# Where a small matmul batch stands in the seven-product strides: after the fourth matmul of a phase, or after the eighth

## The chip, the cores and the metric

The kernel runs on one Trainium2 chip, on all 8 of its cores. Each core takes 2048 tokens of one of four sequences (core = 2 x sequence + half) and also reads the first half of the sequence to carry the attention state into the second. The time is device time in microseconds of the slowest core. The kernel before took 1460.01 us, the median of 3 runs (1458.9 to 1462.82).

## The reference

```python
# x: (4, 4096, 1024) f32
x = x + layernorm(attn(layernorm(x)))        # linear attention on random features, 16 heads of 64
x = x + layernorm(ffn(layernorm(x)))

def ffn(x):                                  # 64 rails of width 16, 4 heads, each widened by 4
    xr = x.reshape(b, t, 64, 16)
    y = einsum('btri,hrij->bthrj', xr, rail_maker)
    z = einsum('bthrj,hrkj->bthrk', y, rail_up_proj)
    h = gelu(z.reshape(b, t, 16384))
    return h @ w_cproj.T                     # 16384 -> 1024
```

The change lies in `ffn` alone, in the order in which TensorE works on `z` and on `h @ w_cproj.T`.

## The kernel before

The program is written out by hand, one function for each engine; each engine works through its own list in order, and semaphores tie the lists together. The attention and both layernorms of the first half of the layer come first, for about 540 us. Then comes the FFN.

**Tiling of the FFN.** The 16384 hidden columns are cut into 16 groups of 1024, the 2048 tokens into 4 blocks of 512. A pair (group, block) is a **stride**; there are 64, in the order of the table `STR`. The two small matrices of a rail were multiplied into one at the start (`railsM`), so that `z` is one matmul per 128 columns with only 32 rows of contraction. `rails_batch(k)` (L944 to L969) makes half of a stride's `z`: four matmuls of 32 rows, each in its own quarter of the array's rows, into `psZ`, which takes all of it. Batches 2st and 2st+1 belong to stride st. ScalarE (`gelu`, L1794 to L1807) waits for the batch (`p_ra`), turns `psZ` into `h` with two Gelu instructions (L1804, L1806) and reports it (`a_ge`).

**The seven products.** In 51 strides (`SEVEN`: groups 2 to 14 but for the first stride of group 2) the 512 x 1024 by 1024 x 1024 product is done with seven products of half-size blocks in place of eight (a Strassen-Winograd scheme). Each is a **phase** of eight matmuls, `product(st, i, 0)` for 128 tokens of each half and `product(st, i, 1)` for the next 128, four matmuls of 128 x 512 each (L999 to L1039). The phases run P1, P5, P2, P4, P7, P6, P3 (i = 0 to 6). They alternate between the two halves of `psB`. Before its first matmul a phase waits on `v_oa` until VectorE has gathered the phase before the last, and on what else it reads: P1 on the weights' two DMAs and `a_ge`, P5 on the sums of `h` (`v_S`) and of weights (`g_t`), P2 on `a_ge`, P4 on `g_t`, P7 on `v_S` and `g_t`, P6 and P3 on `v_S`. `product(st, i, 1)` waits for nothing; its last matmul reports the phase (`p_cp`).

VectorE adds each phase into the f32 output `oacc` (`gather`, L1558 to L1563), and between gathers builds the sums of parts of `h`: `hsum3` after gather 0, `hsum2` after gather 1, `hsum4` after gather 2, and `hsum1` of the next stride between gathers 5 and 6. GpSimd builds the sums of weights a group ahead (`wsums`), each step paced by a count of `p_cp`, and issues the weight loads.

The other 13 strides (`c_proj`) have four phases of sixteen matmuls; the batches stand there between the two halves of the second and the fourth. The change does not touch them.

In a seven-product stride the batches of the next stride stand in phases 1 and 4:

```python
for i in range(7):
    product(st, i, 0)
    if i in (1, 4):
        rails_batch(2 * st + 2 + i // 4)
    product(st, i, 1)
```

Of the kernel before, what the change touches and what calls it, by code (L numbers as in the profile page):

```python
# [204 lines left out]
def build_nc():  # L205
# [29 lines left out]
    with es:  # L235
# [148 lines left out]
        def tensor_program(t):  # L384
# [559 lines left out]
            def rails_batch(k):  # L944

                st, b = k // 2, k % 2
                grp, tb = STR[st]
                c0 = grp * 8 + b * 4
                ps = psZ
                if k == 0:  # L950

                    ps = psB
                    t.wait_ge(S["dlt"], 16 * 4)
                    t.wait_ge(S["v_A"], 4 * NC)
                    t.wait_ge(S["a_S"], 1 + 2 * NC - 1)
                    t.wait_ge(S["v_ks"], NC + 2 * NC - 1)
                    t.wait_ge(S["a_fq"], 4 * NC)
                elif k == 1:

                    t.wait_ge(S["v_ctx"], 6 * NC)  # L960
                    t.wait_ge(S["v_tc"], 2 * NC)
                    t.wait_ge(S["a_o"], 4 * NC)
                else:
                    t.wait_ge(S["a_ge"], k)
                t.wait_ge(S["a_tl"], n["tl"])
                for rg in range(4):
                    m = t.matmul(ps[:, rg * 512:(rg + 1) * 512],  # L967
                                 railsM[rg * 32:(rg + 1) * 32, (c0 // 4) * 128:(c0 // 4) * 128 + 128],
                                 AP(l3[tb], rg * 32 * 4096 + ((c0 // 4) % 8) * 128,  # L969
                                    [[4096, 32], [1024, 4], [1, 128]]),  # L970
                                 start=True, stop=True, tile_position=(rg * 32, 0))
                m.then_inc(S["p_ra"], 1)
                n["ra"] += 1

            def late_tl(k):
                t.wait_ge(S["a_ge"], n["ra"])
                t.wait_ge(S["v_lt"], k + 1)
                turn(0, lnt[k % 2]).then_inc(S["p_tl"], 1)
                n["tl"] = k + 1

            def c_proj(st, tt, halves=(0, 1)):
                grp = STR[st][0]
                ph = BASE[st] + tt
                if ph >= 2:
                    t.wait_ge(S["v_oa"], ph - 1)
                for cc in range(4 * halves[0], 4 * halves[-1] + 4):
                    if tt == 0 and cc % 4 == 0:
                        t.wait_ge(S["dwc%d%d" % (grp % 2, cc // 4)], 16 * (grp // 2 + 1))
                        t.wait_ge(S["a_ge"], 2 * st + cc // 4 + 1)
                    for oh in range(2):  # L990
                        c = (ph % 2) * 1024 + oh * 512
                        m = t.matmul(psB[:, c:c + 512],  # L992
                                     hb[st % 3][:, cc * 512 + tt * 128:cc * 512 + tt * 128 + 128],
                                     wcb[grp % 2][:, cc * 1024 + oh * 512:cc * 1024 + oh * 512 + 512],
                                     start=(cc == 0), stop=(cc == 7))
                if halves[-1]:
                    m.then_inc(S["p_cp"], 1)

            def product(st, i, p):  # L999

                grp, u = STR[st][0], NSEVEN[st]
                h, w, q = hb[st % 3], wcb[grp % 2], grp % 2
                ph, P = BASE[st] + i, PHASES[i]
                if p == 0:
                    t.wait_ge(S["v_oa"], ph - 1)
                    if P == "P1":
                        for hf in range(2):
                            t.wait_ge(S["dwc%d%d" % (grp % 2, hf)], 16 * (grp // 2 + 1))
                        t.wait_ge(S["a_ge"], 2 * st + 1)
                    elif P == "P5":  # L1010
                        t.wait_ge(S["v_S"], 4 * u + 1)
                        t.wait_ge(S["g_t"], 16 * (grp - 2) + 4)
                    elif P == "P2":
                        t.wait_ge(S["a_ge"], 2 * st + 2)
                    elif P == "P4":
                        t.wait_ge(S["g_t"], 16 * (grp - 2) + 12)
                    elif P == "P7":
                        t.wait_ge(S["v_S"], 4 * u + 2)
                        t.wait_ge(S["g_t"], 16 * (grp - 2) + 16)
                    elif P == "P6":  # L1020
                        t.wait_ge(S["v_S"], 4 * u + 3)
                    else:
                        t.wait_ge(S["v_S"], 4 * u + 4)
                c = (ph % 2) * 1024 + p * 512
                for rg in range(4):
                    ha, hc = rg * 512 + p * 128, rg * 256 + p * 128
                    lhs = {"P1": h[:, ha:ha + 128], "P2": h[:, 2048 + ha:2048 + ha + 128],
                           "P4": h[:, 2304 + ha:2304 + ha + 128], "P5": hs1[:, hc:hc + 128],
                           "P6": hs2[:, hc:hc + 128], "P7": hs3[:, hc:hc + 128],
                           "P3": hs4[:, hc:hc + 128]}[P]  # L1030
                    wa, wt = rg * 1024, rg * 512
                    rhs = {"P1": w[:, wa:wa + 512], "P2": w[:, 4096 + wa:4096 + wa + 512],
                           "P3": w[:, 4608 + wa:4608 + wa + 512], "P7": w[:, wa + 512:wa + 1024],
                           "P5": t1[q][:, wt:wt + 512], "P6": t2[q][:, wt:wt + 512],
                           "P4": t4[q][:, wt:wt + 512]}[P]
                    m = t.matmul(psB[:, c:c + 512], lhs, rhs,  # L1036
                                 start=(rg == 0 and P in ("P1", "P5", "P6", "P7")), stop=(rg == 3),
                                 skip_group_check=True)
                if p:  # L1039
                    m.then_inc(S["p_cp"], 1)  # L1040
# [16 lines left out]
            for st in range(NSTR):  # L1057
                if SEVEN[st]:
                    for i in range(7):
                        product(st, i, 0)  # L1060
                        if i in (1, 4):
                            rails_batch(2 * st + 2 + i // 4)
                        product(st, i, 1)
                    continue
                for tt in range(2 if st == 0 else 0, 4):
                    T = 4 * st + tt
                    if tt % 2 == 0:
                        c_proj(st, tt)

                        if T // 2 - 1 < NT - NA:  # L1070
                            late_tl(NA + T // 2 - 1)
                    else:
                        c_proj(st, tt, (0,))
                        if T // 2 + 2 < 2 * NSTR:
                            rails_batch(T // 2 + 2)
                        c_proj(st, tt, (1,))
# [1176 lines left out]
        with nc.Block() as blk:  # L2253
            blk.tensor(tensor_program)
            blk.vector(vector_program)
            blk.scalar(scalar_program)
            blk.sync(sync_program)
            blk.gpsimd(gpsimd_program)
# [97 lines left out]
```

## Time and profile before

| | |
|---|---|
| median of 3 runs | 1460.01 us (1458.9 to 1462.82) |
| profiled execution, its own time | 1462.74 us |
| its span on the slowest core (core 0) | 1461.2 us |
| spans of the 8 cores | 1449.6 to 1461.2 us |
| mean granted TensorE clock of the 8 cores | 0.987 to 0.993 of full speed |
| instructions | 27881 |

The profile is of core 0. A busy share is the time in which an engine works on an instruction; matmuls are pipelined, so one record of 379 ns stands for a matmul of which the next can start 215 ns later, and starts, not ends, are what to compare on TensorE. The FFN runs from 541.8 us of the span to its end; the stretch of 44 seven-product strides that follow each other evenly (groups 3 to 13) runs from 733.65 to 1320.20.

### The profile page before, as it was taken

How to read it: one execution, taken by the hardware profiler on the slowest of the kernel's cores; microseconds unless marked ns; L12 is line 12 of the kernel's file. 1: busy time of each engine (PE TensorE's matmuls, PEld its weight loads, DVE VectorE, ACT ScalarE, POOL GpSimd, SP SyncE). 2: the span in 40 equal slices, each digit the busy share in tenths (PEclk: the TensorE clock that was granted, in tenths of full speed). 3: DMA queues.
4: the chain of work that ended last, by engine and by line, in shares of the span. 5: the costliest groups of instructions: out<-in, count | busy, mean ns of one | idle time of the engine just before them, and what ended most of it. 6: DMA issues, size and time to landing. Idle time of an engine off the chain costs nothing.

```text
span 1461.2 us, 27881 instructions; the slowest of 8 cores (1449.6 to 1461.2 us)
## 1 busy us (share of the span) xinstructions
PE 1374.9 (94%) x9456; PEld 697.2 (48%) x9456; DVE 1080.1 (74%) x1534; ACT 682.6 (47%) x1059; POOL 342.3 (23%) x323
## 2 busy tenths in 40 slices
PE   4899999999999979999899999999999999998996
PEld 3566776666666534444333333333333333333332
DVE  5466657887777766735888888888888878885887
ACT  2677787777777744532222322232323232322446
POOL 2000000000000101105523532532432442340333
PEclk9999999999999989999999999999999999998998
DMA  8942212332232664403333033033023113215334
GB/s 152 185 107 60 59 30 74 103 105 73 87 110 73 107 185 178 159 1 58 58 59 59 1 59 58 1 59 58 13 46 58 26 33 59 33 26 116 105 126 173
DMA packets 46584, 114.31 MB, mean 78 GB/s; under 512 B 4177, under 2 KB 8401, under 8 KB 46417
## 3 DMA queue, kind: packets, MB, share of 16 engines
q0 software_dynamic: 31440, 69.51, 24.7%
q1 hardware_dynamic: 15010, 43.02, 9.0%
q8 instruction: 83, 1.36, 0.4%
q14 instruction: 51, 0.42, 0.1%
HBM read 129.59 MB, written 26.21 MB: 107 GB/s over the span
## 4 chain that ended last, share of the span: by engine, by line
PE 73%; DVE 7%; ACT 5%; issue 4%; DMA 4%; DVEq 4%; ACTq 2%; POOL 0%; SPq 0%; POOLq 0%
PE psB L1036 41%; PE psP L437 9%; PE psB L992 6%; PE psP L479 4%; PE psP L618 3%; DMA wc<-wcT 3%; PE psZ L967 2%; DVE oacc L1563 1%; DVEq L1083 1%; PE psPt L409 1%; DVE oacc L1531 1%; ACT eK L1725 1%; ACT sK L1726 1%; DVE st L1081 1%; DMA xt<-x_own 1%
## 5 line engine op out<-in xcount | busy, mean ns | idle before, releaser
L1563 DVE TENSOR_TENSOR oacc<-oacc,psB 128x1024 f32<-128x1024 f32 x357 | 435.0, 1219 | 120.1 <-PE psB L1036 118.8
L1804 ACT ACTIVATE h<-psZ 128x1024 bf16<-128x1024 f32 x127 | 130.0, 1023 | 555.2 <-PE psZ L967 555.1
L992 PE MATMUL psB<-wc,h 128*128 128x512 bf16 x832 | 193.1, 387 | 13.4 <-DMA wc<-wcT 6.5
L1036 PE MATMUL psB<-wc,hs 128*128 128x512 bf16 x816 | 201.3, 379 | 1.4 <-DVE oacc L1563 1.3
L1036 PE MATMUL psB<-wc,h 128*128 128x512 bf16 x816 | 192.6, 379 | 4.9 <-DVE oacc L1563 1.7
L992 PEld LDWEIGHTS psB<-wc,h 128*128 128x128 bf16 x832 | 79.2, 99 | 116.2 <-issue 32.5
L437 PE MATMUL psP<-xT,wk_bf 128*128 128x256 bf16 x1024 | 128.3, 278 | 5.5 <-DMA wk_bf<-wqkvT 3.4
L479 PE MATMUL psP<-wv_bf,xT 128*128 128x512 bf16 x512 | 130.1, 379 | 0.6 <-DVE ctx L1206 0.6
L1036 PEld LDWEIGHTS psB<-wc,h 128*128 128x128 bf16 x816 | 76.2, 97 | 112.6 <-issue 27.9
L1806 ACT ACTIVATE h<-psZ 128x1024 bf16<-128x1024 f32 x127 | 129.3, 1018 | 0.0
L1036 PEld LDWEIGHTS psB<-wc,hs 128*128 128x128 bf16 x816 | 68.5, 97 | 110.9 <-issue 49.7
L1036 PE MATMUL psB<-t_even,hs 128*128 128x512 bf16 x432 | 106.7, 379 | 4.9 <-DVE oacc L1563 3.1
L437 PEld LDWEIGHTS psP<-xT,wk_bf 128*128 128x128 bf16 x1024 | 99.8, 100 | 22.2 <-issue 7.1
L1036 PE MATMUL psB<-t_odd,hs 128*128 128x512 bf16 x384 | 94.9, 380 | 0.0
L1623 DVE TENSOR_TENSOR oacc<-oacc,psB 128x1024 f32<-128x1024 f32 x32 | 38.9, 1216 | 46.7 <-PE psB L992 46.4
L618 PE MATMUL psP<-wout_bf,ctxT 128*128 128x512 bf16 x256 | 67.1, 386 | 3.5 <-ACT ao L1763 1.5
L2234 POOL TENSOR_TENSOR wc<-wc 128x512 bf16<-128x512 bf16 x52 | 62.3, 1203 | 32.7 <-PE psB L1036 32.7
L437 PE MATMUL psP<-xT,wq_bf 128*128 128x256 bf16 x512 | 63.9, 273 | 5.9 <-ACT zQ L1662 4.7
L1662 ACT ACTIVATE zK<-psP,bqkv_sb 128x256 bf16<-128x256 f32 x128 | 52.8, 470 | 31.2 <-PE psP L437 27.9
L1036 PEld LDWEIGHTS psB<-t_even,hs 128*128 128x128 bf16 x432 | 39.1, 97 | 58.0 <-issue 19.5
L2223 POOL TENSOR_TENSOR t_even<-wc 128x512 bf16<-128x512 bf16 x28 | 33.9, 1215 | 130.6 <-PE psB L1036 115.7
L479 PEld LDWEIGHTS psP<-wv_bf,xT 128*128 128x128 bf16 x512 | 45.4, 98 | 39.5 <-issue 1.4
(187 smaller groups left out, 2003.5 us busy)
## 6 DMA issues: line engine op xcount, KB each, us to landing
wc<-wcT POOLq DMA_DIRECT2D x32, 1024.0 KB, 15.0
xl<-x_own SPq DMA_DIRECT2D x16, 512.0 KB, 4.1
ao_dr<-ao SPq DMA_DIRECT2D x32, 256.0 KB, 2.0
ai<-ao_dr POOLq DMA_DIRECT2D x16, 512.0 KB, 5.4
xt<-x_own POOLq DMA_DIRECT2D x16, 512.0 KB, 5.4
x_dr<-xt POOLq DMA_DIRECT2D x16, 512.0 KB, 3.2
y_out<-oacc SPq DMA_DIRECT2D x15, 512.0 KB, 4.0
xl<-x_carry SPq DMA_DIRECT2D x14, 512.0 KB, 5.5
```

The lines of the kernel that those rows point to most:

```text
L437: m = t.matmul(psP[k][:, jj * 256:(jj + 1) * 256], w[:, c:c + 128], AP(xT[b % 2], db * 128, [[2048, 128], [1024, 2], [1, 128]]), start=(db ...
L479: t.matmul(ps[:, :], xT[b % 2][:, tt * 1024 + db * 128:tt * 1024 + db * 128 + 128], wv_bf[:, db * 1024 + oh * 512:db * 1024 + oh * 512 + 512],
L618: t.matmul(ps[:, :], ctxT[tt][:, db * 128:db * 128 + 128], wout_bf[:, db * 1024 + oh * 512:db * 1024 + oh * 512 + 512], start=(db == 0), s ...
L992: m = t.matmul(psB[:, c:c + 512], hb[st % 3][:, cc * 512 + tt * 128:cc * 512 + tt * 128 + 128], wcb[grp % 2][:, cc * 1024 + oh * 512:cc * ...
L1036: m = t.matmul(psB[:, c:c + 512], lhs, rhs, start=(rg == 0 and P in ("P1", "P5", "P6", "P7")), stop=(rg == 3), skip_group_check=True)
L1563: v.tensor_tensor(q, q, AP(psB, (ph % 2) * 1024, [[2048, 128], [512, 2], [1, 512]]), op=ALU.add).then_inc(S["v_oa"], 1)
L1623: v.tensor_tensor(acc, acc, ps, op=ALU.add).then_inc(S["v_oa"], 1)
L1662: m = a.activation(z[:, c:c + 256], ps[:, jj * 256:jj * 256 + 256], AF.Identity, bias=bqkv_sb[:, col + 2 * i + jj:col + 1 + 2 * i + jj])
L1804: a.activation(hb[st % 3][:, b * 2048:b * 2048 + 1024], ps[:, 0:1024], AF.Gelu)
L1806: a.activation(hb[st % 3][:, b * 2048 + 1024:(b + 1) * 2048], ps[:, 1024:2048], AF.Gelu).then_inc(S["a_ge"], 1)
L2223: g.tensor_tensor(r1, b12, b11, op=ALU.subtract).then_inc(S["g_t"], 1)
L2234: g.tensor_tensor(b12, b22, b12, op=ALU.subtract).then_inc(S["g_t"], 1)
```

## The change

A batch that stood between `product(st, i, 0)` and `product(st, i, 1)` now stands behind `product(st, i, 1)`, still in phases 1 and 4. Nothing else differs: same instructions, same waits.

```diff
                 if SEVEN[st]:
                     for i in range(7):
                         product(st, i, 0)
+                        product(st, i, 1)
                         if i in (1, 4):
                             rails_batch(2 * st + 2 + i // 4)
-                        product(st, i, 1)
                     continue
```

TensorE, phases 1 and 4 of the second seven-product stride of group 2, with the semaphores that a matmul waits for. P5 is `psB<-t_even,hs`, P2 `psB<-wc,h`; the batch is `psZ<-l_3,railsM`; in the second piece P7 is `psB<-wc,hs` and P6 `psB<-t_even,hs`.

```order
 L1036 MATMUL psB<-t_even,hs 128x512 [waits sem_v_oa,sem_v_S,sem_g_t]
-L1036 MATMUL psB<-t_even,hs 128x512 x3
-L967 MATMUL psZ<-l_3,railsM 128x512 [waits sem_a_ge,sem_a_tl]
-L967 MATMUL psZ<-l_3,railsM 128x512 x3
-L1036 MATMUL psB<-t_even,hs 128x512 x4
+L1036 MATMUL psB<-t_even,hs 128x512 x7
+L967 MATMUL psZ<-l_3,railsM 128x512 [waits sem_a_ge,sem_a_tl]
+L967 MATMUL psZ<-l_3,railsM 128x512 x3
 L1036 MATMUL psB<-wc,h 128x512 [waits sem_v_oa,sem_a_ge]
 L1036 MATMUL psB<-wc,h 128x512 x7
```

The batch has moved behind four matmuls of P5, and it now stands directly ahead of P2's two waits.

```order
 L1036 MATMUL psB<-wc,hs 128x512 [waits sem_v_oa,sem_v_S,sem_g_t]
-L1036 MATMUL psB<-wc,hs 128x512 x3
-L967 MATMUL psZ<-l_3,railsM 128x512 [waits sem_a_ge,sem_a_tl]
-L967 MATMUL psZ<-l_3,railsM 128x512 x3
-L1036 MATMUL psB<-wc,hs 128x512 x4
+L1036 MATMUL psB<-wc,hs 128x512 x7
+L967 MATMUL psZ<-l_3,railsM 128x512 [waits sem_a_ge,sem_a_tl]
+L967 MATMUL psZ<-l_3,railsM 128x512 x3
 L1036 MATMUL psB<-t_even,hs 128x512 [waits sem_v_oa,sem_v_S]
 L1036 MATMUL psB<-t_even,hs 128x512 x7
```

The same in phase 4: the batch stands behind all of P7 and directly ahead of the two waits of P6. This happens twice in each of 51 strides, 102 batches in all. The lists of VectorE, ScalarE, GpSimd and SyncE are unchanged.

A batch behind which a single wait stands is there before, in the strides of four phases, unchanged by the edit:

```order
 L992 MATMUL psB<-wc,h 128x512 x7
 L967 MATMUL psZ<-l_1,railsM 128x512 [waits sem_a_ge,sem_a_tl]
 L967 MATMUL psZ<-l_1,railsM 128x512 x3
 L992 MATMUL psB<-wc,h 128x512 [waits sem_v_oa]
 L992 MATMUL psB<-wc,h 128x512 x7
```

Nothing moves here; it is the nearest pattern of before to the new one: batch, wait, matmuls into `psB`.

## Rows read from the trace of the kernel before

**Rows 1.** The page: busy time and share of the span, by engine.

```profile
PE 1374.9 (94%) x9456; PEld 697.2 (48%) x9456; DVE 1080.1 (74%) x1534; ACT 682.6 (47%) x1059; POOL 342.3 (23%) x323
```

**Rows 2.** The page: chain that ended last, by engine.

```profile
PE 73%; DVE 7%; ACT 5%; issue 4%; DMA 4%; DVEq 4%; ACTq 2%; POOL 0%; SPq 0%; POOLq 0%
```

**Rows 3.** Busy time by stretch: the 44 even strides, then the last stretch.

```profile
core 0: us, PE busy (x) PEld busy (x) DVE busy (x) ACT busy (x) POOL busy (x), PEclk, DMA share, GB/s
...
733.65:1320.20 586.55, 583.65 (x2816) 229.54 (x2817) 474.74 (x485) 170.55 (x176) 222.14 (x198) 1.00 0.25 40
1320.20:1461.20 141.00, 116.81 (x536) 45.94 (x536) 107.64 (x128) 62.92 (x75) 35.34 (x14) 0.93 0.44 135
```

**Rows 4.** Timeline, one even stride: start us, length us, engine, line; behind it idle time.

```profile
906.79 1.89 PE L1036 MATMUL psB<-wc,h 128*128 128x512 bf16 x8
...
908.51 1.03 PE L1036 MATMUL psB<-t_even,hs 128*128 128x512 bf16 x4
908.78 1.22 DVE L1563 TENSOR_TENSOR oacc<-oacc,psB 128x1024 f32<-128x1024 f32 x1 [0.72 <-PE psB L1036]
...
909.47 0.40 PE L967 MATMUL psZ<-l,railsM 32*128 32x512 bf16 x4
...
909.80 1.04 PE L1036 MATMUL psB<-t_even,hs 128*128 128x512 bf16 x4
909.92 0.68 DVE L1546 TENSOR_TENSOR hs<-h 128x1024 bf16<-128x1024 bf16 x1
...
910.67 1.89 PE L1036 MATMUL psB<-wc,h 128*128 128x512 bf16 x8
910.94 1.22 DVE L1563 TENSOR_TENSOR oacc<-oacc,psB 128x1024 f32<-128x1024 f32 x1 [0.34 <-PE psB L1036]
...
912.42 1.89 PE L1036 MATMUL psB<-t_even,h 128*128 128x512 bf16 x8
912.68 1.22 DVE L1563 TENSOR_TENSOR oacc<-oacc,psB 128x1024 f32<-128x1024 f32 x1
...
914.25 1.02 PE L1036 MATMUL psB<-wc,hs 128*128 128x512 bf16 x4
...
914.60 1.21 DVE L1563 TENSOR_TENSOR oacc<-oacc,psB 128x1024 f32<-128x1024 f32 x1
...
915.21 0.40 PE L967 MATMUL psZ<-l,railsM 32*128 32x512 bf16 x4
...
916.41 1.89 PE L1036 MATMUL psB<-t_even,hs 128*128 128x512 bf16 x8
916.68 1.22 DVE L1563 TENSOR_TENSOR oacc<-oacc,psB 128x1024 f32<-128x1024 f32 x1 [0.87 <-PE psB L1036]
916.69 1.02 ACT L1806 ACTIVATE h<-psZ 128x1024 bf16<-128x1024 f32 x1
...
918.15 1.89 PE L1036 MATMUL psB<-wc,hs 128*128 128x512 bf16 x8
918.41 1.22 DVE L1563 TENSOR_TENSOR oacc<-oacc,psB 128x1024 f32<-128x1024 f32 x1 [0.51 <-PE psB L1036]
...
919.55 0.68 DVE L1542 TENSOR_TENSOR hs<-h 128x1024 bf16<-128x1024 bf16 x1
...
920.10 0.38 PE L1036 MATMUL psB<-wc,h 128*128 128x512 bf16 x1
```

**Rows 5.** Timeline of TensorE at a batch that had to wait, in a four-phase stride.

```profile
601.83 0.40 PE L967 MATMUL psZ<-l,railsM 32*128 32x512 bf16 x4 [0.99 <-ACT l L1791]
602.16 1.04 PE L992 MATMUL psB<-wc,h 128*128 128x512 bf16 x4
```

**Rows 6.** Waits of the last stretch, from 1320.20 us: for the weights' DMA.

```profile
PE psB L992 <- DMA wc<-wcT: 5.8, 2, 4.4
```

**Rows 7.** Core by core: span and mean granted clock, the slowest core and the fastest.

```profile
core 0: 1461.2 us, clock 0.987
...
core 4: 1449.6 us, clock 0.993
```

## The prediction

> **What bounds the kernel now.** I read the page first. TensorE is busy for 94% of the span [rows 1] and has 73% of the chain that ended last, VectorE 7% [rows 2]. So an engine with little air is about to have its list reordered, and the question is how much air it has where the edit is. The table of stretches answers that for 44 of the 51 strides: 586.55 us, or 13.33 a stride, TensorE busy for 583.65 of them at the full granted clock, 1.00, VectorE for 474.74 [rows 3]. The other seven-product strides stand ahead of it and in the last stretch, where TensorE is busy for 116.81 of 141.00.
>
> A busy TensorE is not one at its peak, so I then read the starts in the timeline of one even stride [rows 4]. The phases start at 906.79, 908.51, 910.67, 912.42, 914.25, 916.41 and 918.15, and the next stride at 920.10. I count time t from 906.79. The phases last 1.72, 2.16, 1.75, 1.83, 2.16, 1.74 and 1.95, together 13.31. An unhindered phase is 1.72, that is 0.215 for each of its eight matmuls. The phases with a batch are 0.44 longer. Seven times 1.72 and twice 0.44 make 12.92, so 0.39 us of each stride is TensorE held back: 0.03 at the start of phase 3, 0.11 at phase 4, 0.02 at phase 6 and 0.23 at phase 0 of the next stride.
>
> What holds it? Each phase needs the gather of the phase before the last. Gather 1 ends at 910.94 + 1.22 = 912.16 and phase 3 starts 0.26 later; gather 2 ends at 913.90, phase 4 starts 0.35 later; gather 4 at 917.90, phase 6 0.25 later; gather 5 at 919.63, phase 0 0.47 later. These phases have 2, 3, 2 and 4 semaphore waits in the lists, so the extra time goes up by about 0.10 for each wait beyond the second. The loop that binds is therefore: end of a phase, 0.26 to 0.27 later its gather, 1.22 of gather, 0.25 to 0.47 to the phase that waits. That is 1.74 to 1.96 against 1.72 of matmuls between them. Where a batch stands in between (2.16), nothing is held. VectorE itself is not late: it idles 0.34 to 0.87 ahead of gathers 0, 1, 4 and 5.
>
> **The change, part by part.** Nothing is added or removed; 102 batches move past four matmuls each.
>
> *The batch's own price.* From 908.51 to the batch at 909.47 are 0.96 for four matmuls that need 0.86, so the array takes the batch 0.10 late. The next matmul follows 0.33 later (909.80), and phase 2 another 0.87 later [rows 4]. So a batch costs 0.10 + 0.33 = 0.43 in the middle of a phase. At the end of the phase there is the same change from full-height matmuls to quarter-height ones and back, once each way, so I take the same 0.43: phase 1 starts at t = 1.72, its eight matmuls are through at 3.44, the batch starts at 3.54 and phase 2 at 3.87, where it starts at 3.88 now. No change.
>
> *The waits behind the batch.* Phases 2 and 6 have two waits each, and these now stand directly behind the batch, where before four matmuls without a wait did. Before shows no such place, so I bound it. Downwards nothing can be gained, since the following matmul never came sooner than 0.33 behind a batch. Upwards, two waits at 0.10 each and no cover would give 0.20. The nearest row is the batch at 601.83: TensorE stood idle for 0.99 ahead of it, so there was no lead at all, one wait stands directly behind it in the list, and the next matmul still comes 0.33 later [rows 5]. The wait was passed while the batch streamed. I take nothing; in an even stride the gather concerned is also long done (gather 0 ends at t = 3.21, gather 3 at 9.02, the phases start at 3.87 and 9.60).
>
> *The gathers.* Phases 1 and 4 now report 0.43 sooner. Gather 1 could start at t = 3.44 + 0.27 = 3.71; hsum3 holds VectorE until 909.92 + 0.68, t = 3.81, so it starts at about 3.9 in place of 4.15 and ends at 5.12 in place of 5.37. Phase 3 is then free to start when TensorE is, at 3.88 + 1.72 = 5.60, in place of 5.63. But this 0.03 comes back: phase 4 waits for gather 2, and gather 2 starts by the end of phase 2, which has not moved (5.60 + 0.27 = 5.87; now 5.89). It ends at 7.09 to 7.11, and phase 4 starts 0.35 later, at 7.44 to 7.46; now 7.46. So 0.03 less at phase 3 is 0.02 to 0.03 more at phase 4. The second half repeats it: gather 4 starts at about 9.45 in place of 9.89 (gather 3 ends at 9.02), phase 6 loses its 0.02, gather 5 goes by the end of phase 5, which starts at 9.60 to 9.62 in both, and phase 0 still comes 0.47 behind gather 5. Sum for a stride: 0 to -0.04, for 51 strides 0 to -2 us. I take 0, since both savings lead into a loop that has not moved.
>
> *ScalarE.* Both batches come four matmuls, 0.86, later. Batch 2 now starts at 915.21 and its second Gelu ends at 916.69 + 1.02 = 917.71, 2.50 behind it. After the change the batch starts at t = 7.46 + 1.72 + 0.10 = 9.28 and `h` is there at 11.78. The first that needs it is hsum1, at 919.55, t = 12.76. That leaves 0.98 of cover where there was 1.84. The first batch's `h` is needed a whole half-stride later, and `psZ` is free (11.78) before the next stride's batch (13.31 + 3.54). Cost 0. If the cover were gone, hsum1 would be late, with gather 6 behind it on VectorE.
>
> *GpSimd and DMA.* Steps of GpSimd that count phase 1 or 4 may start 0.43 sooner; they work a group ahead. In the last stretch TensorE waits 5.8 us for the weights' DMA [rows 6], whose start hangs on a count that phase 3 completes, which stays where it was. In that stretch phases 1 and 2 also wait for late gathers, with the batch on the near side of the wait both before and after. Cost 0, with 1 us either way for what these few uneven strides may do.
>
> Sum: 0, between -3 and +1. The profiled execution took 1462.74 us (span 1461.2), which is 2.7 above the median of the three runs; the change leaves both where they are, so I predict the median, 1460.0. Spans of the cores in one execution go from 1449.6 to 1461.2 at granted clocks of 0.993 and 0.987 [rows 7], so the slowest core is the one that lost most clock, and a stretch of low clock more or less moves the result by 2 or 3 us whatever the edit does. The runs of before differ by 3.9 us, 0.27%, so 0.3% (4.4 us) is about what can be told from no change.
>
> **Rivals.**
>
> *Slower: the waits show.* If TensorE's sequencer passes the two waits only when the batch is through, each of 102 batches costs up to 0.20, together 20 us: 1480; if one of them shows, 0.10 each, 10 us: 1470. It decides from the point where the waits are passed later than about 0.3 behind the batch's start. For it speaks that every held phase shows 0.10 a wait. Against it, [rows 5]. Chance 0.05.
>
> *Slower: `h` comes too late.* The place is hsum1. Price: nothing up to 0.98 us of delay beyond the 0.86 counted, then nearly all of it, 51 strides times the excess; 0.2 of excess would be 10 us: 1470. Nothing in the row suggests such a delay. Chance 0.02.
>
> *Faster: the batch's overhead vanishes at a phase's end.* Of the 0.43, 0.215 is streaming and 0.215 the change of form. If the array stood empty at a phase's end anyway, as it does where phases are held, that part would be free: 102 times 0.215, 22 us: 1438. Against it: there is no held time at the starts of phases 2 and 5, and behind the idle 0.99 the exit still took 0.33 [rows 5]. Only the entry's 0.10 could go, 10 us: 1450. Chance 0.04. The Trainium skill, in "TensorEngine Tiling (Array Packing)", section Key Properties, says that a change of tiling mode drains TensorE. By that rule a batch is best put where the array is drained in any case, and this change would gain the 22 us if a phase's end were such a place; the rows put it at 0, since the phase ends that the change uses are unheld.
>
> *Faster: the air is taken out.* Had the batches gone to the held phases, up to 0.39 a stride, 20 us, could go. The edit keeps them in phases 1 and 4, so at most the 0.04 of phases 3 and 6 does: 1458, which still counts as no change.
>
> The edit does what it says; the lists show it in all 51 strides.
>
> **How the numbers follow.** My case, no change, with the -3 to +1 of the sum and the scatter of runs, has 0.89. Of that a little falls outside 0.3% by scatter alone: 0.02 on each side. So faster is 0.04 + 0.02 = 0.06, slower 0.05 + 0.02 + 0.02 = 0.09, the same 0.85. The range takes in the sum's -3, its +1 and the scatter: 1456.0 to 1464.0. The rivals lie outside it, with 0.11; the rest of what is left out is scatter.
>
> **What would show it.** In an even stride of the changed profile: eight matmuls in one row ahead of the batch, 1.82 from the phase's start to the batch; 0.33 from the batch to the next phase; phase 3 starting 1.72 to 1.73 behind phase 2 and phase 4 about 1.86 behind phase 3; the stride at 13.27 to 13.31. Gather 1 starts at t = 3.9, gather 4 at 9.45, hsum1 still at 12.76 without a wait for ScalarE. I am wrong if the gap behind a batch is over 0.33, if VectorE waits for `h` ahead of hsum1, or if the start of phase 4 or of the next stride's phase 0 has moved by more than 0.05.

## The result, and the profile after

The changed kernel takes 1463.48 us (median of 19 runs), the kernel before 1460.68 in the same comparison; the ratio is 1.0022, 95% interval 1.0014 to 1.003. In some executions the cores of one die run at a lower granted clock and take longer; the medians count these, the ratios leave them out. That is 2 to 4.4 us slower: inside the range of 1456.0 to 1464.0 and short of the 0.3% that the prediction called a difference, but clear of zero, and above the sum's -3 to +1, on the side on which it had allowed least. So something costs some 3 us that the sum had at 0.

The page of the changed kernel first (slowest core: core 6), against [rows 1, 2]; the last number of each item of the first line is a count of instructions:

```profile
PE 1370.8 (94%) x9456; PEld 703.6 (48%) x9456; DVE 1087.1 (74%) x1534; ACT 684.2 (47%) x1059; POOL 342.5 (23%) x323
...
PE 71%; DVE 7%; DMA 6%; ACT 5%; DVEq 5%; issue 4%; ACTq 2%; POOL 0%; SPq 0%; POOLq 0%
```

VectorE is the one engine that works clearly longer, 1087.1 us in place of 1080.1, with the same 1534 instructions: the first hint that some of its instructions got slower.

Then the even strides. This is the timeline of one of them in the changed kernel (start, length, engine, line), the counterpart of [rows 4]:

```profile
905.22 1.89 PE L1036 MATMUL psB<-wc,h 128*128 128x512 bf16 x8
...
906.94 1.89 PE L1036 MATMUL psB<-t_even,hs 128*128 128x512 bf16 x8
...
908.77 0.40 PE L967 MATMUL psZ<-l,railsM 32*128 32x512 bf16 x4
...
909.09 1.90 PE L1036 MATMUL psB<-wc,h 128*128 128x512 bf16 x8
909.20 1.22 DVE L1563 TENSOR_TENSOR oacc<-oacc,psB 128x1024 f32<-128x1024 f32 x1 [0.16 <-issue]
...
910.83 1.89 PE L1036 MATMUL psB<-t_even,h 128*128 128x512 bf16 x8
...
912.68 1.89 PE L1036 MATMUL psB<-wc,hs 128*128 128x512 bf16 x8
...
914.50 0.40 PE L967 MATMUL psZ<-l,railsM 32*128 32x512 bf16 x4
...
914.83 1.90 PE L1036 MATMUL psB<-t_even,hs 128*128 128x512 bf16 x8
...
917.97 0.68 DVE L1542 TENSOR_TENSOR hs<-h 128x1024 bf16<-128x1024 bf16 x1
...
918.52 1.89 PE L1036 MATMUL psB<-wc,h 128*128 128x512 bf16 x8
```

Eight matmuls ahead of each batch, 1.82 to 1.83 from the phase's start to the batch, 0.32 to 0.33 behind it: the batch costs what it cost. Gather 1 starts at t = 3.98 (3.9 foretold), phase 3 comes 1.74 behind phase 2, phase 4 1.85 behind phase 3, hsum1 at t = 12.75 with no wait for `h`, and the stride takes 13.30 in place of 13.31. The 44 even strides are not the place; they gained:

```profile
727.54:1313.76 586.22, 582.41 (x2816) 235.82 (x2817) 478.35 (x486) 170.56 (x176) 222.76 (x198) 1.00 0.24 40
1349.68:1455.67 105.99, 86.19 (x401) 34.65 (x399) 88.19 (x102) 55.61 (x68) 33.75 (x12) 0.95 0.40 139
```

These are the stretch of the even strides and the stretch from stride (14,1) to the end, on core 0 of the changed kernel (columns as in [rows 3]). The same two on core 0 before took 586.55 and 103.34. So 0.33 us were won in 44 strides and 2.65 lost in the last six. VectorE's busy time is up by 2.61 in the latter (85.58 before); its 3.6 more in the even strides do not show in their time. The other cores agree. From the first gather of (14,1) to the end of the span, taken from the starts of the gathers on each core, it is 99.3 to 99.7 us before and 101.9 to 102.2 after; for the even strides 586.3 to 586.9 and 586.1 to 586.2. By these stretches the change costs 2.6 - 0.5 = 2.1 us, a ratio of 1.0014, the low end of the interval. The measured ratio has 1.1 us more. They are within the scatter of the stretches that are left, group 2 (46.1 us before, 46.5 after, 44.6 to 48.2 from core to core over the profiles here) and the one with the wait for group 15's weights; if they are real, their cause is open.

The loss comes in three equal parts. From the first gather of stride (14,tb) to the first of (15,tb) the median core takes 18.18, 18.15 and 18.15 us before (tb = 1, 2, 3) and 19.03, 19.01 and 19.00 after. The stretches from (15,tb) to the next stride of group 14 take 12.38 in both, and the one from (15,3) to the end 20.14 and 20.18.

**Where in the last stretch.** Groups 14 and 15 alternate by token block. Behind stride (14,tb) VectorE turns four quarter tiles of `oacc` back to the output's basis (`turn_basis`, two instructions, L1531). Meanwhile ScalarE applies the last layernorm to the four tiles of the block before (`last_apply`, L2025), and GpSimd adds the residual to each (`add_x1`, L2240). In ScalarE's list `last_apply` stands behind the Gelus of the second batch. Here is the kernel before at stride (15,1), whose matmuls start at 1372.85:

```profile
1368.07 0.40 PE L967 MATMUL psZ<-l,railsM 32*128 32x512 bf16 x4
1368.62 1.28 ACT L1804 ACT_TABLE_LOAD   x1 [3.20 <-PE psZ L967]
...
1371.73 4.63 ACT L2025 ACTIVATE oacc<-oacc,rsf 128x1024 f32<-128x1024 f32 x4
1373.18 2.37 POOL L2240 TENSOR_TENSOR oacc<-oacc,xt 128x1024 f32<-128x1024 f32 x1 [50.97 <-ACT oacc L2025]
1374.33 5.60 DVE L1531 TENSOR_TENSOR oacc<-oacc 128x1024 f32<-128x1024 f32 x2
1375.53 3.32 POOL L2240 TENSOR_TENSOR oacc<-oacc,ai 128x1024 f32<-128x1024 f32 x1
1381.37 0.38 PE L992 MATMUL psB<-wc,h 128*128 128x512 bf16 x1 [1.02 <-DVE oacc L1623]
```

And the changed kernel at the same place, matmuls from 1364.71:

```profile
1360.79 0.39 PE L967 MATMUL psZ<-l,railsM 32*128 32x512 bf16 x4
1361.34 1.28 ACT L1804 ACT_TABLE_LOAD   x1 [3.12 <-PE psZ L967]
...
1364.46 4.63 ACT L2025 ACTIVATE oacc<-oacc,rsf 128x1024 f32<-128x1024 f32 x4
1365.91 2.35 POOL L2240 TENSOR_TENSOR oacc<-oacc,xt 128x1024 f32<-128x1024 f32 x1 [50.30 <-ACT oacc L2025]
1366.16 6.47 DVE L1531 TENSOR_TENSOR oacc<-oacc 128x1024 f32<-128x1024 f32 x2
1374.07 0.38 PE L992 MATMUL psB<-wc,h 128*128 128x512 bf16 x1 [1.87 <-DVE oacc L1623]
```

Count from the first matmul of the stride. The batch is 0.86 later (4.78 ahead of the stride, then 3.92), so are the Gelus, `last_apply` and the first add: 0.33 and then 1.20 behind the stride's start. `turn_basis` starts at the same point, 1.48 and 1.45, but takes 6.47 in place of 5.60, and TensorE's wait for VectorE is 1.87 in place of 1.02. Why it takes longer is to be read from the two engines together. `turn_basis` starts while the first add runs, and its first half is through 1.08 to 1.09 behind the add's end in both kernels (1374.33 + 2.31 = 1376.64 against 1375.55; 1366.16 + 3.18 = 1369.34 against 1368.26). It waits until GpSimd's instruction is over. The later the add starts, the longer that is. The second half takes 3.37 in both kernels: GpSimd's second add (3.32 in place of 2.35) is itself held until the first half is over, and the second half then waits for it, wherever the first add stood. In stride (14,0), where there are no adds, the two take 1.22 each.

The theory (A), then: 0.87 us of delay on ScalarE, passed through GpSimd into an instruction of VectorE that TensorE waits for, three times. Its rivals are a cost at each phase's end in all strides (B), the wait for the weights of group 15 (C; 23.5 us from the first gather of (14,0) to that of (15,0) in this profile, 22.3 before), and a delay of the Gelus that costs its own length in any case (D).

### The profile page after: what moved, and what is told of

Read it like the earlier page. It is cut to its first block, busy times and chain, and to the rows that moved or that the text cites. A ratio compares the mean times of both kernels' runs of the same rounds, so it can differ in the third digit from the quotient of the medians.

```text
span 1459.4 us, 27881 instructions; the slowest of 8 cores (1454.0 to 1459.4 us)
## 1 busy us (share of the span) xinstructions
PE 1370.8 (94%) x9456; PEld 703.6 (48%) x9456; DVE 1087.1 (74%) x1534; ACT 684.2 (47%) x1059; POOL 342.5 (23%) x323
## 4 chain that ended last, share of the span: by engine, by line
PE 71%; DVE 7%; DMA 6%; ACT 5%; DVEq 5%; issue 4%; ACTq 2%; POOL 0%; SPq 0%; POOLq 0%
PE psB L1036 41%; PE psP L437 9%; PE psB L992 5%; PE psP L479 4%; PE psP L618 3%; DMA wc<-wcT 3%; PE psZ L967 2%; DMA ao_dr<-ao 2%; DMA xt<-x_own 1%; DVEq L1083 1%; PE psPt L409 1%; DVE oacc L1563 1%; ACT sK L1726 1%; ACT eK L1725 1%; DVE st L1081 1%
## 5 line engine op out<-in xcount | busy, mean ns | idle before, releaser
L1036 PE MATMUL psB<-wc,hs 128*128 128x512 bf16 x816 | 192.6, 379 | 0.8 <-DVE oacc L1563 0.6
L992 PEld LDWEIGHTS psB<-wc,h 128*128 128x128 bf16 x832 | 78.9, 99 | 117.6 <-issue 32.6
L1036 PEld LDWEIGHTS psB<-wc,hs 128*128 128x128 bf16 x816 | 76.1, 97 | 107.1 <-issue 22.8
L1036 PEld LDWEIGHTS psB<-wc,h 128*128 128x128 bf16 x816 | 72.3, 97 | 112.6 <-issue 39.3
L1036 PE MATMUL psB<-t_even,hs 128*128 128x512 bf16 x432 | 102.2, 379 | 6.2 <-DVE oacc L1563 3.5
L1036 PE MATMUL psB<-t_odd,hs 128*128 128x512 bf16 x384 | 91.0, 380 | 0.0
```

The costliest lines, as they stand in the source:

```text
L992: m = t.matmul(psB[:, c:c + 512], hb[st % 3][:, cc * 512 + tt * 128:cc * 512 + tt * 128 + 128], wcb[grp % 2][:, cc * 1024 + oh * 512:cc * ...
L1036: m = t.matmul(psB[:, c:c + 512], lhs, rhs, start=(rg == 0 and P in ("P1", "P5", "P6", "P7")), stop=(rg == 3), skip_group_check=True)
```

## The experiments

Runs without an interval have their time in us in its place, of one execution. The stretch "14,1 to end" below is the median over the eight cores of the time from the first gather of stride (14,1) to the end of the span; "even" is that from the first gather of (3,0) to the first of (14,0). `turn_basis` is the median over the cores and the strides (14,1) to (14,3).

| kernel | ratio (95%) | even, us | 14,1 to end, us | turn_basis, first + second half |
|---|---|---|---|---|
| before | 1 | 586.7 | 99.4 | 2.31 + 3.37 |
| changed | 1.0022 (1.0014 to 1.003) | 586.2 | 102.0 | 3.18 + 3.37 |
| e1_g14_middle | 0.9998 (0.9986 to 1.001) | 586.2 | 99.4 | 2.31 + 3.36 |
| e2_g14_end | 1.0011 (1.0002 to 1.002) | 586.7 | 102.0 | 3.18 + 3.36 |
| e3_only_second | 1464.8 us | 586.6 | 101.9 | 3.18 + 3.36 |
| e4_only_first | 1461.7 us | 586.4 | 99.4 | 2.31 + 3.37 |
| e5_g14_after_six | 1457.7 us | 586.7 | 96.8 | 1.22 + 1.22 |
| e12_act_delay | 1462.9 us | 586.7 | 102.1 (100.5 to 102.5) | 3.38 + 3.36; in (14,3) 1.22 + 3.39 |
| e6_end_pool_waits | 0.9988 (0.9977 to 0.9998) | 586.2 | 98.2 | 1.22 + 1.22 |
| e7_middle_pool_waits | 0.999 (0.9981 to 1.0) | 586.8 | 97.8 | 1.22 + 1.22 |
| e9_held_ends_pool_waits | 0.9962 (0.995 to 0.9975) | 583.6 | 97.7 | 1.22 + 1.22 |
| e11_even_only | 0.9913 (0.9897 to 0.9929) | 573.0 | 99.4 | 2.31 + 3.36 |
| e10_best | 0.9888 (0.987 to 0.9906) | 573.0 | 96.9 | 1.22 + 1.22 |

**Which strides: e1_g14_middle and e2_g14_end.** One keeps the change outside group 14, the other in group 14 alone.

```diff
 for i in range(7):
+    late = STR[st][0] != NG - 2        # e2: == NG - 2
     product(st, i, 0)
-    if i in (1, 4):
+    if i in (1, 4) and not late:
         rails_batch(2 * st + 2 + i // 4)
     product(st, i, 1)
+    if i in (1, 4) and late:
+        rails_batch(2 * st + 2 + i // 4)
```

> The changed kernel, but with the four strides of group 14 back in the old order (batch in the middle of the phase); the other 47 seven-product strides keep the new one. Theory A (the whole loss lies in the last stretch: the second batch of group 14 comes 0.87 us later, so ScalarE starts its last_apply and GpSimd its add (L2240) later, and VectorE's turn_basis (L1531) then overlaps them longer, 3.18 + 3.37 us in place of 2.31 + 3.37, three times): L1531 is back at about 2.31 and 3.37 us, the last stretch takes what it took before, and the 44 even strides keep their 0.5 us gain: 0.5 us faster than before, ratio 0.9997. Rival B (a batch at a phase's end costs in every stride, some 0.06 us each): the loss stays at 47/51 of the 3.2 us measured, ratio 1.002. Rival C (the weights' DMA of group 15 is waited for longer, 1.2 us in the one pair of profiles): ratio 1.0008, with the longer wait still there.

> The kernel before, with only the four strides of group 14 in the new order. Theory A: L1531 takes 3.18 and 3.37 us in strides (14,1) to (14,3), the time from the first gather of stride (14,1) to the end goes up by 2.6 us, the even strides stay at 13.31: 2.6 us slower than before, ratio 1.0018. Rival B: 4 strides of 51, 0.25 us, ratio 1.0002. Rival C: ratio 1.0008, or 1.0000 if that wait is scatter.

The rows of L1531 (now L1534) from 1350 us on, e1 and then e2; the three numbers are shortest, median and longest in ns:

```profile
L1534 DVE TENSOR_TENSOR oacc<-oacc x6: 2304/2834/3362, 1374.8 to 1438.1; 128x1024 f32<-128x1024 f32 x6
```

```profile
L1534 DVE TENSOR_TENSOR oacc<-oacc x6: 3178/3271/3361, 1371.6 to 1437.4; 128x1024 f32<-128x1024 f32 x6
```

Four of 51 strides carry the whole loss: the last stretch is 99.4 without them and 102.0 with them alone. B is out: with the change in the 47 other strides alone the even stretch gains 0.5 us, and the ratio of e1 excludes B's 1.002. The ratio of e2, 1.0011, is below the expected 1.0018, which its interval just holds. C finds no support either: that stretch is 22.1 us in e2 and 22.5 in e1, and from 20.5 to 25.6 from core to core over all the profiles here, with the batches in either place, so the 1.2 us of the first pair is within its scatter.

**Which batch: e3_only_second and e4_only_first.** `late` is `i == 4` in one and `i == 1` in the other, in all strides.

> Only the batch of phase 4 at the phase's end, the one of phase 1 in the middle, in all 51 strides. Theory A: the loss hangs on the second batch alone, so L1531 takes 3.18 and 3.37 us and the last stretch 2.6 us more, as in the changed kernel. If the first batch mattered through last_rstd4 or the Gelus ahead of it: 2.31 and 3.37 here.

> Only the batch of phase 1 at the phase's end, the one of phase 4 in the middle, in all 51 strides. Theory A: L1531 at 2.31 and 3.37 us, the last stretch as before the change, the even strides between 13.30 and 13.31. Rival: the last stretch is longer here as well.

The second batch alone brings the loss (101.9), the first none (99.4). That fits ScalarE's list, in which `last_apply` waits behind the Gelus of the second.

**No batch moved: e12_act_delay.** The kernel before with three tiny activations more on ScalarE, ahead of `last_apply` in group 14; they write three columns that nothing reads for the output.

```diff
 if grp == NG - 2 and tb:
+    for _ in range(3):
+        a.drain()
+        a.activation(small_f[:, 6:9], small_f[:, 9:12], AF.Identity)
+    a.drain()
     for r in range(4):
         last_apply(4 * tb - 4 + r, 0, 1024)
```

> The kernel before, no batch moved; in group 14 ScalarE does three tiny extra activations of 128 x 3 with drains (about 0.27 us each, 0.8 in all; they write a scratch vector) between the second Gelu pair and last_apply. Theory A (the delay of last_apply and so of GpSimd's adds is the whole cause, not TensorE's order): turn_basis goes from 2.31 + 3.37 towards 3.18 + 3.37 and the last stretch from 99.4 to about 102 us. Rival E (it takes the batch's later place on TensorE as well): last stretch stays at 99.4, since the extra work is off its path.

Its timeline at stride (15,1), core 0:

```profile
1365.41 0.75 ACT L2038 ACTIVATE small_f<-small_f 128x3 f32<-128x3 f32 x3
1366.29 4.64 ACT L2025 ACTIVATE oacc<-oacc,rsf 128x1024 f32<-128x1024 f32 x4
1367.74 2.35 POOL L2244 TENSOR_TENSOR oacc<-oacc,xt 128x1024 f32<-128x1024 f32 x1 [51.11 <-ACT oacc L2025]
1367.80 6.67 DVE L1531 TENSOR_TENSOR oacc<-oacc 128x1024 f32<-128x1024 f32 x2
```

The add now starts 0.06 ahead of `turn_basis`, and that takes 6.67, with TensorE's list as before. From the first gather of (14,1) to that of (15,1) it is 19.24 us where the kernel before has 18.18, and 19.22 for 18.15 in (14,2): 1.06 more each, the 1.07 by which `turn_basis` got longer. So what the changed kernel passes on is the time of `last_apply`, and the order on TensorE matters through it.

The sum of 102.1 is near the expected 102 by luck, though. In (14,3) `turn_basis` came first on all eight cores, the add 0.11 to 0.15 behind it, and its first half took 1.22 (the shortest of the six on core 2):

```profile
L1531 DVE TENSOR_TENSOR oacc<-oacc x6: 1225/3370/3394, 1373.3 to 1437.7; 128x1024 f32<-128x1024 f32 x6
```

That stride takes 17.08 in place of 18.15. By the three together the last stretch is 100.5, and so it is on core 2. On six cores 1.7 us come on top in one of the strides (15,1) and (15,2) (14.06 where 12.38 are usual). There TensorE had stood for 2.08 us waiting for VectorE, and just behind that its granted clock was 0.50, that is 1.2 of 2.4 GHz, as on core 0 (on cores 2 and 7 it stayed at 1.00):

```profile
1407.50 2.75 PE L992 MATMUL psB<-wc,h 128*128 128x512 bf16 x8 [2.08 <-DVE oacc L1623]
1408.50:1411.50 3.00, 2.78 (x8) 1.06 (x7) 2.84 (x5) 0.00 (x0) 2.08 (x1) 0.50 0.85 291
```

**Delay as such, or its place: e5_g14_after_six.** The second batch of group 14 stands still later, behind phase 5.

```diff
 for i in range(7):
+    g14 = STR[st][0] == NG - 2
     product(st, i, 0)
-    if i in (1, 4):
+    if i == 1 or i == 4 and not g14:
         rails_batch(2 * st + 2 + i // 4)
     product(st, i, 1)
+    if i == 5 and g14:
+        rails_batch(2 * st + 3)
```

> The kernel before, but in group 14 the second batch stands behind phase 5, that is 2.6 us later than before and 1.7 later than in the changed kernel. Theory A (what costs is how VectorE's turn_basis and GpSimd's adds overlap, not the delay as such): the adds now begin when the first half of turn_basis is over, which then takes 1.22 us, the second about 3.3: together 1.1 us less than before, the last stretch (99.4 us before, 102.0 changed) goes to about 96.5, at most 98. Rival D (each us of delay of the Gelus is handed on to the end): three times 2.6 more than before, 107 us.

```profile
1364.07 2.36 DVE L1534 TENSOR_TENSOR oacc<-oacc 128x1024 f32<-128x1024 f32 x2
1364.08 4.63 ACT L2028 ACTIVATE oacc<-oacc,rsf 128x1024 f32<-128x1024 f32 x4
1365.53 3.13 POOL L2243 TENSOR_TENSOR oacc<-oacc,xt 128x1024 f32<-128x1024 f32 x1 [50.83 <-ACT oacc L2028]
```

Three times the delay, and the stretch is 2.6 us shorter than before (96.8) where D gave 107. Now `turn_basis` comes first, and it is GpSimd's add that takes 3.13 in place of 2.35. The expectation had the second half of `turn_basis` slowed. It wasn't: the halves start 1.14 apart, so at 1365.53, when the add begins, the second was already running, and nothing of `turn_basis` was left to be held up.

**The overlap taken away: e6_end_pool_waits and e7_middle_pool_waits.** The changed kernel and the one before, each with one wait more on GpSimd.

```diff
 def add_x1(tile):
...
     g.wait_ge(S["a_ap"], tile + 1)
+    g.wait_ge(S["v_oa"], BASE[STR.index((NG - 1, tile // 4 + 1))] + 1)
```

> The changed kernel with one wait more: each of GpSimd's twelve adds (add_x1) also waits until VectorE has made the first gather of the stride of group 15 in which it falls, so that it can't overlap turn_basis. Theory A: both halves of turn_basis take 1.22 us in place of 3.18 and 3.37; phase 1 of the strides of group 15 goes from 5.9 to its 3.9 of matmuls, the last stretch to 93 to 96 us; 1.0 to 1.5 us a stride come from there alone; ratio 0.996 (0.994 to 0.998). If GpSimd is not the cause: L1531's line stays at over 3 us and the time at 1.002.

> The kernel before with the same wait. Theory A: with the overlap gone, the place of the batch no longer matters in the last stretch: within 0.3 us of the run with the batches at the end, and turn_basis at 1.22 + 1.22. If the delay of the Gelus costs by another way as well, the run with the batches at the end stays 2.6 us longer there.

VectorE and GpSimd in e7 at stride (15,1), core 3:

```profile
1370.85 2.36 DVE L1531 TENSOR_TENSOR oacc<-oacc 128x1024 f32<-128x1024 f32 x2
1373.28 1.22 DVE L1623 TENSOR_TENSOR oacc<-oacc,psB 128x1024 f32<-128x1024 f32 x1
```

```profile
1374.72 2.34 POOL L2241 TENSOR_TENSOR oacc<-oacc,xt 128x1024 f32<-128x1024 f32 x1 [52.74 <-DVE oacc L1623]
```

With the overlap gone, `turn_basis` takes 2.36 in both, and of the 2.6 us between the two places of the batch 0.4 is left (98.2 against 97.8), a little over the 0.3 expected. It lies behind the first gather of (15,3) alone (24.5 against 24.1); the strides ahead of it are alike. Its cause is open.

The gain is smaller than expected: 98.2 in e6 where 93 to 96 were, and a ratio of 0.9988 where 0.994 to 0.998 were. From one stride of group 14 to the next e6 gains 2.0 us and e7 1.2, not the 4.1 and 3.2 by which `turn_basis` got shorter, for TensorE had waited only 1.87 and 1.02 for it. And the adds now end later: the part behind the first gather of (14,3) went from 38.3 to 39.0 us in e7, where on core 3 VectorE's own first residual add waits 1.76 for the DMA of its input and takes 2.55 in place of 1.23. Leaving the adds free and letting them come second, as in e5, does better.

**A version that beats both: e9_held_ends_pool_waits, then e10_best and e11_even_only.** The prediction had read 0.39 us a stride in which TensorE is held, and said that the change did not put its batches there. So put them there. e9: the first batch ahead of phase 0, the second behind phase 3.

```diff
+first = SEVEN[st - 1]
+if first:
+    rails_batch(2 * st + 2)
 for i in range(7):
     product(st, i, 0)
-    if i in (1, 4):
-        rails_batch(2 * st + 2 + i // 4)
+    if i == 1 and not first:
+        rails_batch(2 * st + 2)
     product(st, i, 1)
+    if i == 3:
+        rails_batch(2 * st + 3)
```

> A version that may beat both: the batches stand where TensorE is held by a gather (0.23 us ahead of phase 0, 0.11 ahead of phase 4), the first batch ahead of phase 0 (where the stride before has seven products; otherwise in phase 1 as before), the second behind phase 3, together with GpSimd's wait. By the loop of the even strides (end of a phase to its gather 0.27, gather 1.22, 0.25 to 0.47 to the phase that waits, against 1.72 of matmuls), a batch of 0.43 at a held place takes the hold away: phases 0, 1, 4 and 5 unheld, 0.02 left at 2, 3 and 6; the even stride goes from 13.31 to 12.98 to 13.02, 44 times 0.3 is 13 us, and with the last stretch's 3 to 6 the ratio is 0.987 to 0.990. Rival: the overhead of a batch grows at a held place, because its waits come on top: stride at 13.3, ratio 0.997.

The even stride came out at 13.24 (583.6 / 44 = 13.26 in the mean), near the rival's 13.3, but not for its reason. TensorE in e9, core 1, phases 0 to 3 of a stride:

```profile
1181.92 0.39 PE L967 MATMUL psZ<-l,railsM 32*128 32x512 bf16 x4
1182.25 1.90 PE L1036 MATMUL psB<-wc,h 128*128 128x512 bf16 x8
1183.98 1.89 PE L1036 MATMUL psB<-t_odd,hs 128*128 128x512 bf16 x8
1185.73 1.89 PE L1036 MATMUL psB<-wc,h 128*128 128x512 bf16 x8
1187.71 1.89 PE L1036 MATMUL psB<-t_odd,h 128*128 128x512 bf16 x8
```

And gathers 0 and 1 on VectorE:

```profile
1184.25 1.22 DVE L1568 TENSOR_TENSOR oacc<-oacc,psB 128x1024 f32<-128x1024 f32 x1 [0.94 <-PE psB L1036]
...
1186.24 1.22 DVE L1568 TENSOR_TENSOR oacc<-oacc,psB 128x1024 f32<-128x1024 f32 x1 [0.16 <-issue]
```

The batch's overhead is the same 0.33 to the next matmul; phase 0 is no longer held. But phase 3 is, by 0.26 (1.98). Gather 1 must come behind gather 0, hsum3 and a drain, and starts 1.99 us after gather 0. It ends at 1187.46, and phase 3 starts 0.25 later. Before, the batch in phase 1 had covered that. So e10 has the second batch behind phase 2, and group 14 as in e5, with no wait added on GpSimd; e11 has group 14 as before.

```diff
-first = SEVEN[st - 1]
+g14 = STR[st][0] == NG - 2
+first = SEVEN[st - 1] and not g14
...
     product(st, i, 1)
-    if i == 3:
+    if i == (5 if g14 else 2):         # e11: 2 outside group 14, group 14 as before
         rails_batch(2 * st + 3)
```

> The last try's even stride came out at 13.24 and not 13.0, held by 0.26 us at phase 3: gather 1 must wait for gather 0, hsum3 and a drain (1.99 us from gather 0 to gather 1), and no batch stood in phases 1 and 2 to cover it. So here the second batch stands behind phase 2 (it lies inside the waits of phases 3, 4 and 5 alike), the first still ahead of phase 0; group 14 has its batches as in the run with the batch behind phase 5, and GpSimd has no extra wait. Same theory of the loop: even stride 12.95 to 13.00, 44 strides 572 us in place of 586.7, last stretch about 96.8 in place of 99.4: ratio 0.988 (0.987 to 0.990). Rival: another chain on VectorE turns up (hsum4 ahead of gather 3, 0.2), stride at 13.2, ratio 0.995.

> The same in groups 2 to 13, with group 14 as before the change. Theory A and the loop: the last stretch takes its 99.4 us of before, turn_basis 2.31 + 3.37 in each of its three places, the even strides as in the run above: ratio 0.990.

TensorE in e10, core 1, one stride, and the stretch of 44 even strides on that core:

```profile
1176.52 1.90 PE L1036 MATMUL psB<-wc,h 128*128 128x512 bf16 x8
1178.26 1.89 PE L1036 MATMUL psB<-t_odd,hs 128*128 128x512 bf16 x8
1180.00 1.89 PE L1036 MATMUL psB<-wc,h 128*128 128x512 bf16 x8
1181.82 0.39 PE L967 MATMUL psZ<-l,railsM 32*128 32x512 bf16 x4
1182.15 1.90 PE L1036 MATMUL psB<-t_odd,h 128*128 128x512 bf16 x8
1183.88 1.89 PE L1036 MATMUL psB<-wc,hs 128*128 128x512 bf16 x8
1185.63 1.89 PE L1036 MATMUL psB<-t_odd,hs 128*128 128x512 bf16 x8
1187.36 1.89 PE L1036 MATMUL psB<-wc,hs 128*128 128x512 bf16 x8
...
1189.51 0.39 PE L1036 MATMUL psB<-wc,h 128*128 128x512 bf16 x1
```

```profile
733.85:1306.64 572.79, 572.35 (x2817) 233.23 (x2814) 474.55 (x485) 170.67 (x176) 224.10 (x198) 1.00 0.27 41
```

Every phase now takes 1.72 to 1.75 without its batch, and this stride 12.99 (13.02 in the mean of the 44, where 12.95 to 13.00 were expected). e11 shows the even strides alone, 0.9913; e10 adds the last stretch, 0.9888, some 16 us faster than before. The difference of the two in the last stretch, 99.4 to 96.9, is what e5 had given.

## Why the prediction was right or wrong

*The batch's own price, and the waits behind it: right.* 0.43 foretold; 1.83 to the batch less the 1.72 of the phase, and 0.32 to 0.33 behind it, make the same. The two waits directly behind the batch add nothing of their own: on core 0 of the changed kernel the next matmul comes 0.33 behind the batch in 118 of 124 places. The other six are phases in groups 2 and 14 that wait for a late gather, as such phases do before the change too (0.81 at 1363.30, stride (14,1)). The rule of the Trainium skill that a change of tiling mode drains TensorE ("TensorEngine Tiling (Array Packing)", Key Properties) gave no gain at these unheld phase ends, as the rows had said. Where e9 and e10 put a batch at a held place, its price stayed and the hold went, which is a gain by the gather loop and not by the drain.

*The gathers: right.* 0 to -0.04 a stride foretold, -0.01 measured (13.31 to 13.30), with phase 3's saving handed back at phase 4 as worked out. Every sign that the prediction named lies in an even stride, and all of them came out as foretold; none lay in the last six strides, where the loss is.

*ScalarE: the step that failed.* It followed the later Gelus to the first reader of `h`, found 0.98 of cover, and put the cost at 0. It did not follow ScalarE's own list behind the Gelus. In groups 3 to 13 nothing stands there but the next Gelus. In group 14 the list goes on with `last_apply`, on which GpSimd's adds wait, and these meet `turn_basis`. For the uneven strides the prediction looked only at TensorE's own waits, for the weights and for gathers, saw that the batch lay on the near side of the wait, and allowed 1 us either way. The runs put 2.6 us there, three times the 0.87 by which `turn_basis` got longer. For VectorE the prediction did name what is queued behind a late instruction (gather 6 behind hsum1); for ScalarE it did not.

*The number.* The sum of -3 to +1 was off by this term: by the stretches it should have been +2.1, at 1462. The forecast of no change and its 1460.0 rest on the missing term. That the measured 1463.5 still lies within 1456.0 to 1464.0 is due to the width given for scatter, not to the mechanism. None of the named rivals is what happened: the waits did not show, `h` was not late, and the slower side that did come true had no place in the list.

## What to carry to other kernels

When an instruction is made later, walk down the rest of its engine's list in every stage of the program, not only to the reader of its result: what is harmless in 48 strides can sit on the path in the last three, whose ScalarE list goes on with the epilogue. Where VectorE and GpSimd both work on tiles in SBUF, the question is who starts first: letting the GpSimd work come second, behind the short VectorE instruction, gave 96.8 us here, where holding it back by a wait until the next gather gave 97.8 and letting it come first 99.4. And a small batch that has to go somewhere on TensorE is best put between two phases of which the second is held by another engine: work that must be done anyway then fills the wait, which here took 14 us out of 587 with nothing removed.

## What the runs showed of the hardware

GpSimd's add and VectorE's two-input instruction on `oacc` take turns by whole instructions. VectorE's takes 1.22 us alone, 2.31 when the add had 1.22 us left, 3.18 when it had 2.09 left and 3.38 when it had 2.29 left: in each case it ends 1.08 to 1.09 us behind the add. In the other order it takes its 1.22, and the add 3.13 in place of 2.35, ending 2.23 behind VectorE's. The Trainium skill, in "SBUF — State Buffer", section "Who interferes with whom", says that a VectorE instruction with two SBUF inputs contends with a GpSimd instruction that reads SBUF, and calls the port pair that they share an exclusive lock; of VectorE's two-port modes it says that whoever issues first has the pair for the whole instruction and the other is fully blocked. The durations above show the same for this instruction, but for 0.12 to 0.14 us by which the second comer is through sooner than its own time behind the first. A gather, which has one input in PSUM, takes its 1.22 beside an add as well (the gather at 1380.00 in the kernel before starts while the add of 1378.81 to 1382.15 runs).
